# A vision tower's last group norm: fill products, one fewer step to the deviation, and the output projection by input half

**Profile.** The page is one execution under the profiler, slowest core; times in us unless marked ns, Lnnn a source line. Parts: engine busy times, 40 slices in busy tenths (PEclk is TensorE's granted clock), DMA queues, the critical chain, the costliest instruction groups (busy, mean ns, idle before and its releaser), DMA issues. The chain is left out here.

```text
span 448.5 us, 7619 instructions
## 1 busy us (share of the span) xinstructions
PE 416.7 (93%) x2783; PEld 225.6 (50%) x2783; DVE 323.6 (72%) x688; ACT 251.2 (56%) x440; POOL 85.9 (19%) x89
## 2 busy tenths in 40 slices
PE   8999999999999998999999898998999888997597
PEld 3562233246665463345665464334666424584473
DVE  6798787887579892877569893789578842656662
ACT  6467677776553658575653658574344686421141
POOL 4580036034320040033330030011000020100120
PEclk9999999999999999999999999999999999999699
DMA  6717031050000400160000500140000000000011
GB/s 216 201 47 289 1 97 48 27 163 1 2 0 16 129 3 0 49 187 2 1 1 3 140 2 1 46 130 15 1 0 4 1 1 1 0 1 1 2 48 49
DMA packets 18525, 21.63 MB, mean 48 GB/s; under 512 B 2860, under 2 KB 17336, under 8 KB 18232
## 3 DMA queue, kind: packets, MB, share of 16 engines
q1 hardware_dynamic: 18488, 21.13, 16.0%
HBM read 6.31 MB, written 2.10 MB: 19 GB/s over the span
## 5 line engine op out<-in xcount | busy, mean ns | idle before, releaser
L968 ACT ACTIVATE probs<-st_ps 128x512 f32<-128x512 f32 x256 | 146.1, 598 | 105.2 <-PE st_ps L505 103.9
L1276 DVE TENSOR_REDUCE negmax<-mx_ps 128x1 f32<-128x512 f32 x256 | 165.7, 682 | 52.8 <-PE mx_ps L505 52.0
L505 PE MATMUL mx_ps<-kr,qr 96*128 96x512 bf16 x256 | 98.3, 386 | 6.1 <-DVE negmax L1276 4.2
L505 PE MATMUL st_ps<-qr,kr 98*128 98x512 bf16 x256 | 96.9, 381 | 1.8 <-ACT probs L968 1.4
L505 PE MATMUL pv_ps<-probs,vaug 128*32 128x512 f32 x512 | 71.1, 604 | 0.0
L505 PEld LDWEIGHTS mx_ps<-kr,qr 96*128 96x128 bf16 x256 | 25.3, 99 | 89.9 <-DVE negmax L1276 63.7
L505 PEld LDWEIGHTS st_ps<-qr,kr 98*128 98x128 bf16 x256 | 24.8, 98 | 16.4 <-ACT probs L968 9.7
L1361 POOL TENSOR_TENSOR grs<-gvar,mhalf 128x2 f32<-128x2 f32 x4 | 2.8, 691 | 113.1 <-DVE gvar L1172 113.1
L1330 POOL TENSOR_TENSOR vaug<-vstage,fpack 128x512 f32<-128x512 f32 x8 | 10.2, 1279 | 72.1 <-PE pv_ps L505 72.1
L1304 POOL TENSOR_TENSOR rstd<-rstd,mhalf 128x2 f32<-128x2 f32 x16 | 11.4, 711 | 57.7 <-DVE rstd L1020 57.7
L505 PEld LDWEIGHTS pv_ps<-probs,vaug 128*32 128x32 f32 x512 | 12.8, 108 | 18.0 <-issue 15.2
(11 more groups left out here) (306 smaller groups left out, 719.8 us busy)
## 6 DMA issues: line engine op xcount, KB each, us to landing
qr<-split SPq DMA_DIRECT2D x48, 128.0 KB, 2.4
kr<-split SPq DMA_DIRECT2D x48, 128.0 KB, 2.4
hid<-weights SPq DMA_DIRECT2D x1, 1920.0 KB, 9.8
hn<-xt SPq DMA_DIRECT2D x3, 512.0 KB, 3.6
out_dram<-hn SPq DMA_DIRECT2D x6, 256.0 KB
rpack<-rest SPq DMA_DIRECT2D x1, 1223.0 KB, 5.6
hid<-front_weights SPq DMA_DIRECT2D x3, 256.0 KB, 4.2
h<-xt SPq DMA_DIRECT2D x1, 512.0 KB, 5.2
```

Of the source, the lines that this page charges most:

```text
L505: return nc.tensor.matmul(o, a, b, start=start, stop=stop, skip_group_check=check)
L968: nc.scalar.activation(probs[:, kt % 2, j, :], st_ps[:, step % 2, :], ACT.Exp).then_inc(exp_done, 1)
L1276: nc.vector.tensor_reduce(negmax[:, n % 2, m % GS:m % GS + 1], mx_ps[:, m % 2, :], AX, ALU.max, negate=True).then_inc(max_done, 1)
```

**Timings so far.**

- time of the profiled execution: 450.27 us
- its span in the profile: 448.5 us
- mean granted TensorE clock: 0.992 of full
- TensorE busy (matmul): 416.7 us, 93%
- VectorE busy: 323.6 us, 72%
- ScalarE busy: 251.2 us, 56%
- GpSimd busy: 85.9 us, 19%

**Task.**

```python
out = ys.transpose(1, 0, 2, 3)                      # (B, L, 8 heads, 32)
mean = out.mean(axis=(1, 3), keepdims=True)         # over all tokens and the 32 features of a head
var = out.var(axis=(1, 3), keepdims=True)
out = (out - mean) * jax.lax.rsqrt(var + EPS)
out = out.reshape(B, L, D) * gn_weight + gn_bias
return out @ Wo.T
```

**Change tried.** In the last batch TensorE makes 4, 3 and 10 products of 128x128 by 128x512 bf16 into the stage's own PSUM bank, after the bank is free and ahead of the wait for the input of GM, GV and WO0. In all batches the deviation of the mean is taken with the head mean read from PSUM, its square and the sum with the variance are one instruction for each feature half, the negated mean is written behind them, and EPS is added to the variance at the end of Y1. In all batches the products of a token-wise projection (FV, OP, RV, WO) run over the input half k in the outer loop and the token tile a in the inner one, and WO0 starts once the first half of z_high is there and waits for the second ahead of its third product.

```diff
--- before.py
+++ after.py
@@ -114,6 +114,7 @@
 VALUES_FIRST, VALUES_BEHIND = (), (6, 10)
 
 PAIRS = ("VT", "HT", "HU")
+FILL = {"GM": 4, "GV": 3, "WO0": 10}
 
 CLS_START = {"C0": 27, "C1": 33, "C2": 38, "C3": 40, "C4": 44}
 NR_LAG = 4
@@ -518,18 +519,20 @@
                             last = mm(o, x[:, k, left], y[:, k, right], n + k == 0, n + k == len(pairs) + KC - 2)
                 return last
 
-            def tokens_out(key, lhs, weights, i, mine, low_ready=None):
+            def tokens_out(key, lhs, weights, i, mine, low_ready=None, second_ready=None):
 
                 pairs = [(lhs[m], weights[n]) for m, n in ((0, 0), (0, 1), (1, 0))] if isinstance(lhs, list) else [(lhs, weights)]
                 of = 2 * KC * len(pairs)
                 for n, (x, y) in enumerate(pairs):
-                    for a in range(2):
-                        at = slice((2 * i + a) * P, (2 * i + a + 1) * P)
-                        for k in range(KC):
-                            count = 2 * KC * n + KC * a + k
+                    for k in range(KC):
+                        for a in range(2):
+                            at = slice((2 * i + a) * P, (2 * i + a + 1) * P)
+                            count = 2 * KC * n + 2 * k + a
                             if mine(count, of):
                                 if n == len(pairs) - 1 and a == k == 0 and low_ready:
                                     low_ready()
+                                if n == a == 0 and k == 1 and second_ready:
+                                    second_ready()
                                 last = mm(bank(key)[:, a * D:(a + 1) * D], x[:, k, at], y[:, k, :], count == 0,
                                           count == of - 1, True)
                 if mine(of - 1, of):
@@ -587,6 +590,9 @@
                 if begin and (name[0] not in "AQ" or name == "Q0"):
                     wait_free(pe, key)
                 o = bank(key)
+                if begin and b == B - 1:
+                    for _ in range(FILL.get(name, 0)):
+                        mm(o, split[:, 0, 0, 0, 0:P], split[:, 0, 0, 0, :], True, True)
                 if name == "MT":
                     pe.wait_ge(max_done, GS * (b + 1))
                     pe.wait_ge(small_in, 16)
@@ -706,12 +712,13 @@
                     pe.wait_ge(g_mean, b + 1)
                     inc_full(mm(o[:, 0:KC], w("headmean"), gmv[:, :, 0], True, True), key)
                 elif name == "GV":
-                    pe.wait_ge(g_dev, b + 1)
+                    pe.wait_ge(g_dev, KC * (b + 1))
                     inc_full(mm(o[:, 0:KC], w("headmean"), gd[:, :], True, True), key)
                 elif name in ("WO0", "WO1"):
                     if begin and name == "WO0":
-                        pe.wait_ge(z_high, KC * (b + 1))
-                    tokens_out(key, z, rwo, int(name[2]), mine, lambda: pe.wait_ge(z_done, KC * (b + 1)))
+                        pe.wait_ge(z_high, KC * b + 1)
+                    tokens_out(key, z, rwo, int(name[2]), mine, lambda: pe.wait_ge(z_done, KC * (b + 1)),
+                               lambda: pe.wait_ge(z_high, KC * (b + 1)))
                 elif name == "U1":
                     if begin:
                         pe.wait_ge(t_high, highs["HU1", b])
@@ -1141,7 +1148,7 @@
                     if b == 0 and ft == 0:
                         wait_drained(dve, ("C4", 0))
                     if b:
-                        dve.wait_ge(g_dev, b)
+                        dve.wait_ge(g_dev, KC * b)
                         dve.wait_ge(z_done, KC * b)
                     vlink(nc.vector.tensor_copy(y[:, ft, S:S + 1], yc[:, ft:ft + 1]))
                     half = (S + 2) // 2
@@ -1152,6 +1159,8 @@
                     last = nc.vector.bn_aggr(gmv[:, ft, :], gst[:, ft, :, :].rearrange("p a b -> p (a b)"))
                     if ft:
                         last.then_inc(g_mean, 1)
+                        dve.wait_ge(g_mean, b + 1)
+                        vlink(nc.vector.tensor_scalar(gmv[:, :, 1], gmv[:, :, 1], EPS, None, ALU.add))
                     else:
                         vlink(last)
                 elif name == "GM":
@@ -1161,18 +1170,19 @@
                     if b:
                         dve.wait_ge(z_done, KC * b)
                         wait_full(dve, ("GV", b - 1))
+                    vlink(nc.vector.tensor_tensor(gvar[:, :], gmv[:, :, 0], bank(key)[:, 0:KC], ALU.subtract))
+                    for ft in range(KC):
+                        nc.vector.scalar_tensor_tensor(out=gd[:, ft:ft + 1], in0=gvar[:, ft:ft + 1], scalar=gvar[:, ft:ft + 1],
+                                                       in1=gmv[:, ft, 1:2], op0=ALU.mult, op1=ALU.add).then_inc(g_dev, 1)
                     inc_drained(nc.vector.tensor_scalar(gmu[:, :], bank(key)[:, 0:KC], -1.0, None, ALU.mult), key)
-                    wait_drained(dve, key)
-                    vlink(nc.vector.tensor_tensor(gvar[:, :], gmv[:, :, 0], gmu[:, :], ALU.add))
-                    vlink(nc.vector.tensor_tensor(gvar[:, :], gvar[:, :], gvar[:, :], ALU.mult))
-                    nc.vector.tensor_tensor(gd[:, :], gvar[:, :], gmv[:, :, 1], ALU.add).then_inc(g_dev, 1)
                 elif name == "GV":
                     wait_full(dve, key)
-                    dve.wait_ge(g_dev, b + 1)
-                    inc_drained(nc.vector.tensor_scalar(gvar[:, :], bank(key)[:, 0:KC], EPS, None, ALU.add), key)
+                    dve.wait_ge(g_dev, KC * (b + 1))
+                    inc_drained(nc.vector.tensor_copy(gvar[:, :], bank(key)[:, 0:KC]), key)
                 elif name == "GZ":
 
                     dve.wait_ge(g_rstd, b + 1)
+                    wait_drained(dve, ("GM", b))
                     if b:
                         dve.wait_ge(z_high, KC * b)
                     vlink(nc.vector.tensor_tensor(gscale[:, :], grs[:, :], w("gnw"), ALU.mult))
```

**After the run.** Change in run time: -0.3%.

The changed kernel takes 450.70 us against 451.56 us for the kernel before (medians of 22 executions each). The ratio of the comparable executions is 0.997, with a 95% interval of 0.9955 to 0.9984. Of 450.86 us that is 1.35 us less (0.7 to 2.0 us), or 449.5 us. The two medians as they stand differ by 0.86 us; both figures lie in the interval.

What follows compares the result with a forecast made beforehand. The last batch's group norm was taken as a serial chain across engines, with TensorE idle and at clock 0.50. Gains of 0.2, 0.2 and 1.0 us, less 0.1 us elsewhere, gave 1.35 us less: 449.5 us, range 448.8 to 450.6.

Steps and rivals of the forecast that it cites:

- GV's product at full clock, 0.2 us less: Last batch's group norm: with the clock held full, GV's product takes GM's 0.37 us, not 0.57 us; 0.2 us less.
- Fewer steps to the deviation, 0.2 us less, the EPS step hidden: Between GM's and GV's products, fewer VectorE steps than the former four save 0.2 us; the EPS step hides behind GM's product.
- WO0 bound by z_low, 1.0 us less: Last batch: after z_low, 0.14 us handover and a 0.63 us last pass end WO0 at 420.87, not 421.91 us; 1.0 us less.
- The product order and the early start bring nothing: At WO0, the wait for z_low ends last, so starting early on the first half of z_high brings nothing more.
- All that follows moves along: Everything after WO0 in the last batch hangs on it and moves by the same 1.4 us.
- The loop loses about 0.1 us: Other batches: one more small VectorE step each, about 0.2 us, mostly in slack; 0.1 us taken off the gain.
- The rival, fills that delay WO0 because the clock falls all the same: Ten fills last 4.3 us at half clock, WO0 starts 0.8 us later, time 451.7 us; slower by over 0.3%: chance 0.06.

**Why the prediction was right, and where a term of it was not.**

The prediction was 449.5 us, from three gains in the last batch's group norm (0.2, 0.2 and 1.0 us, unrounded 0.23, 0.20 and 1.04) and 0.1 us of loss in the loop. The measured ratio of 0.997 (0.9955 to 0.9984) gives 449.5 us. Below, "the last part" is the stretch from the last products of Y1 to the last VectorE instruction, and z_low is the low part of the normalized output, which VectorE makes and the last pass of WO0 reads.

**The main cause is TensorE's clock.** In the serial chain between Y1 and WO0 of the last batch TensorE had next to nothing to do, its granted clock fell from 1.00 to 0.50 (2.4 to 1.2 GHz) at 415.1 us, ahead of GV's product and of the 3.1 us of idle time behind it, and WO0's twelve products took 2.92 us. With 17 fill products in the waits the clock stays at 1.00. The fills alone, put into the kernel before, gave a ratio of 0.9964 (0.994 to 0.9989) and made the last part 1.33 us shorter; all the rest of the change without the fills gave 0.9993 (0.9967 to 1.0019), that is nothing clear of noise. In the profile of that run the last part was 0.84 us shorter than before, as GV's product still had the full clock and WO0 started earlier, but began 0.89 us later. So the gains in the last part do not add up: put on top of the fills, the rest of the change brought 0.15 us there (33.90 to 33.75 us). The mean granted clock says the same: it is 0.999 or 1.000 in 14 of 22 executions of the changed kernel and in none of the 48 of the kernel before that were made beside the experiments, nor in any of the 22 executions of the two variants without the fills ahead of WO0 (no fills at all, or only those of GM and GV). The Trainium skill, "TensorE: Matmul & The Clock Gate", section "What's actually happening", says that the default state is throttled and activity releases it; the trace agrees, with 0.50 and 1.00 as the two levels.

**Point by point.**

- *GV's product at full clock, 0.2 us less:* 0.18 us was measured: from the product's start to the copy of its result it is 0.42 us where it was 0.60 us. It depends on when the clock falls: without any fill the profiled execution lost it only behind this product, which took 0.37 us.
- *Fewer steps to the deviation, 0.2 us less, the EPS step hidden:* between GM's and GV's products it is 1.07 us and not 1.28 us, but the 0.21 us are three things. The fills alone gave 0.06 us of it (1.22 us). Fills and shorter deviation with the EPS step taken back gave 1.02 us, so the shorter deviation is worth 0.20 us. The EPS step did not hide: it costs the 0.05 us up to 1.07 us.
- *WO0 bound by z_low, 1.0 us less:* 1.00 us. The wait changed as forecast: from TensorE at half clock to VectorE's z_low. What was wrong in detail nearly cancelled out, which was luck: the handover took 0.05 us, not 0.14 us, and the last pass 0.78 us up to the add, not 0.65 us.
- *The product order and the early start bring nothing:* with the fills and the old order the last part took 33.76 us, with the new one 33.75 us.
- *All that follows moves along:* from WO0's residual add to the last VectorE instruction it is 24.24 us before and 24.23 us after. The last part is 1.48 us shorter, against 1.4 us forecast; the 0.09 us outside the three terms are an earlier pick-up of GM's product by TensorE.
- *The loop loses about 0.1 us:* this term was mis-sized. The changed kernel reaches the last part 0.90 us later than the kernel before. ScalarE's 16 copies to the tile oT mark how far the loop has come. Of the 0.90 us, 0.21 us are there by the first copy (at 49 us), which three kernels with the same loop reach at 48.90, 49.13 and 49.25 us. Another 0.19 us come up to the 14th copy (at 349 us); 0.16 us of it lie between the second and the third copy (15.54 against 15.38 us), and the same loop without fills did not show them (15.38 us), so they are scatter too. The last 0.49 us come in the two groups behind the 14th copy. That last number is no scatter: the stretch takes 27.57 us in four profiled kernels with the changed VectorE stages and 27.07 or 27.08 us in the two with the old ones at their old place. Six instructions added at the start of VectorE's program, with the old stages and the fills, gave 0.35 us of it, as one instruction behind them (the first z_low of the third batch) then stalled; with the EPS step taken back the stretch took 26.94 us, without the stall. So, by subtraction, the EPS step costs 0.28 us there (VectorE goes from the batch-norm aggregate straight to the next negmax, and that distance grew from 0.13 to 0.45 us), the stall costs 0.35 us, and the shorter deviation gives back 0.13 us (27.07 against 26.94 us).

**Why the total came out right all the same.** By these traces alone the change would be worth 0.6 us (448.5 to 447.9 us of span), and about 1.0 us without the 0.21 and 0.16 us of scatter in the loop. The executions together say 1.35 us by their ratio and 0.86 us by their medians, with an interval from 0.7 to 2.0 us. So the agreement with 449.5 us to the tenth is luck, and closer than the terms deserve: about 0.4 us of loss in the third batch were missed.

**The rival, fills that delay WO0 because the clock falls all the same, did not happen:** the ten fills took 2.32 us from first to last and ended at 418.47 us, 0.14 us ahead of WO0's first product. How long they would have taken at half clock no run showed; four products of 256 columns are 0.86 us apart there in the kernel before (WO0, 419.98 to 420.84 us), which puts ten of 512 columns at an estimated 4.3 us, as forecast.

**The spread between executions** is as large as the gain. Executions of the changed kernel with a mean clock of 0.995 or 0.996 have a median of 451.0 us, those at 0.999 or 1.000 one of 449.9 us. Three profiled variants (the changed kernel with the old product order, the changed kernel without the ten fills ahead of WO0, and the fills alone with six added instructions) show one cause: their clock is 0.50 for a stretch from 59 or 60 us to 62 or 63 us, in the first batch, and their second oT copy comes at 65.5 to 66.0 us and not at 64.2 to 64.7 us. The fills of the last batch do nothing for that place.

**What to carry to other kernels.**

Where a chain of small steps on other engines leaves TensorE idle and a burst of products follows, look at the granted clock of the burst: products without use, sized from measured times to end just ahead of the wait, delayed nothing here, and a burst that had taken 2.9 us ended 1.0 us sooner behind its last input. Fill up to the burst itself: with only the earlier waits filled, the last part took 0.92 us more and no gain clear of noise was left. Moving a step "into the shadow" of one batch's chain moves it onto the path of the other batches if it sits in shared code, so look at its place there too (a version for the last batch alone was not tried here).

**What the runs showed of the hardware.**

- **The moment at which the clock falls varies between kernels and executions.** It fell at 415.1 us before, when TensorE had not stood still for more than 1.2 us at a time since 404 us, at about 418.5 us without fills, and at about 421.3 us with the fills of GM and GV alone, in the last case when products were running again. It came back 3 to 7 us later in each. The Trainium skill, "TensorE: Matmul & The Clock Gate", section "What's actually happening", says that what the chip looks at is free-running and "doesn't reset when your kernel starts"; these different places agree with that.
- **VectorE stalls by up to 0.35 us at certain places of its program.** The first z_low of the third batch has 0.58 us of idle time ahead of it at position 704 of VectorE's compiled instructions (counted from 0, separate waits included), in five kernels (0.57 us in one), with old and new stages, and 0.22 or 0.23 us at 697 and 698. In the changed kernel with the EPS step taken back, position 832 showed 0.35 us and position 448 0.19 us. All of them stand right behind a separate wait instruction. In the kernel before, position 832 holds the first of two batch-norm statistics behind a busy VectorE, and nothing is seen there; in the changed kernel it holds WO0's residual add, which waits 0.82 us for TensorE anyway and loses nothing more. In all seven stalls an 8 KB packet of the profile's instruction queue (q14) starts 0.66 to 0.68 us behind the start of the stalled instruction; at position 832 of the changed kernel such a packet starts 0.13 us ahead of the add. That points to the supply of instructions, but no run changed that supply, so it is not shown. The Trainium skill, "Runtime: NRT & Kernel Launch", section "Instruction fetch mechanics", says that instructions come in blocks of 256 and that crossing from one to the next is mostly hidden. Positions 448 and 704 are that far apart, 832 is only 128 behind 704, and 0.35 us was not hidden.
- **TensorE takes up a product sooner behind fills.** GM's product started 0.05 us behind the end of the statistics with fills ahead of it (414.79 to 414.84) and 0.14 us behind it without (before, and 414.79 to 414.92 in the changed kernel without fills). For WO0's first product it is 0.05 us with its fills and 0.14 us without them.
